# Four stages of a graph network on one core: VectorE's maxima loop turned, a ring emptied eight turns ahead, subtractions and a carry copy moved in their engines' order

**Profiler page.** How to read it: one execution, slowest core, us unless ns; L and a number is a source line. 1 busy time by engine, 2 the same in 40 slices (tenths; PEclk the granted TensorE clock), 3 DMA queues, 4 the chain that set the end, 5 groups by cost and what they waited for, 6 DMA issues and landing times. The chain is left out here.

```text
span 5721.9 us, 126440 instructions
## 1 busy us (share of the span) xinstructions
PE 4415.7 (77%) x29811; PEld 3179.5 (56%) x29812; DVE 4318.5 (75%) x7320; ACT 2936.8 (51%) x6356; POOL 3207.5 (56%) x2486
## 2 busy tenths in 40 slices
PE   1258876777658888857886688888887999999994
PEld 0246654565536666636664666777666455555552
DVE  4856653555469999966664788888888899999998
ACT  1446643566423333316663067777776555555552
POOL 0157763666557776727774277777770444444442
PEclk8589996888769888869997899999999999999997
DMA  3433332444423333323342133443442222222220
GB/s 115 165 73 88 93 88 58 116 115 117 115 61 79 79 79 80 82 59 78 89 93 73 42 77 77 77 77 78 77 76 59 67 66 65 66 66 66 65 65 25
DMA packets 386172, 455.76 MB, mean 80 GB/s; under 512 B 150616, under 2 KB 318314, under 8 KB 386001
## 3 DMA queue, kind: packets, MB, share of 16 engines
q1 hardware_dynamic: 315926, 435.08, 27.2%
q0 software_dynamic: 68640, 19.90, 5.2%
q10 hardware_dynamic: 1560, 0.18, 0.0%
HBM read 400.43 MB, written 52.05 MB: 79 GB/s over the span
## 5 line engine op out<-in xcount | busy, mean ns | idle before, releaser
L644 POOL DMA_INDIRECT work<-table,work x990 | 1210.3, 1223 | 686.0 <-issue 370.3
L1681 PE MATMUL bank<-msplit,work 125*128 125x208 bf16 x8910 | 1029.1, 270 | 104.6 <-DVE wide L1016 39.8
L629 POOL DMA_INDIRECT ring<-table,stage x660 | 798.1, 1209 | 407.7 <-issue 267.8
L1681 PEld LDWEIGHTS bank<-msplit,work 125*128 125x128 bf16 x8910 | 814.9, 104 | 158.8 <-ACT work L725 40.3
L666 POOL DMA_INDIRECT wide<-x_table,wide x495 | 611.4, 1235 | 321.1 <-issue 136.4
L690 ACT ACTIVATE wide<-wide 125x240 f32 (+2 forms) x715 | 313.1, 447 | 814.3 <-DVE wide L1039 371.6
L1457 DVE TENSOR_TENSOR_SCAN work<-work,carry,bank 128x375 f32<-128x375 f32 x600 | 563.0, 981 | 197.4 <-issue 141.5
L686 POOL TENSOR_TENSOR work<-work 125x768 f32<-125x768 f32 x200 | 364.4, 1822 | 595.6 <-ACT work L902 595.6
L1691 PE MATMUL bank<-wide 125*128 x2700 | 409.2, 199 | 345.0 <-issue 253.4
L1016 DVE TENSOR_TENSOR wide<-bank,work 125x416 f32<-125x416 f32 (+1 forms) x825 | 444.5, 543 | 276.5 <-PE bank L1681 270.0
L1691 PEld LDWEIGHTS bank<-wide 125*128 125x128 bf16 x2700 | 261.5, 99 | 589.7 <-issue 522.0
(11 more groups left out here) (259 smaller groups left out, 8544.9 us busy)
## 6 DMA issues: line engine op xcount, KB each, us to landing
wide<-S_dram SPq DMA_DIRECT2D x240, 480.0 KB, 3.5
work<-pen_dram SPq DMA_DIRECT2D x300, 187.5 KB
work<-key_dram SPq DMA_DIRECT2D x165, 281.2 KB, 3.9
work<-in_dst_flat SPq DMA_DIRECT2D x200, 183.1 KB
work<-ef_parts SPq DMA_DIRECT2D x500, 72.5 KB
S_dram<-work SPq DMA_DIRECT2D x60, 480.0 KB, 2.5
wide<-rel_dram SPq DMA_DIRECT2D x55, 468.8 KB
ef_parts<-wide SPq DMA_DIRECT2D x330, 58.6 KB
```

The lines of the kernel that those rows point to most:

```text
L629: pool.indirect_dma_start(out=ring[:, k, 0:width], out_offset=None, in_=source, in_offset=bass.IndirectOffsetOnAxis(ap=stage[:, k:k + 1].b ...
L644: pool.indirect_dma_start(out=tring[par][:, NT + k, :], out_offset=None, in_=source, in_offset=bass.IndirectOffsetOnAxis(ap=tstage[par][:, ...
L1681: ins = mm(bank[:, j % 4, c * 256:c * 256 + UW], oh[par][:, m, (2 * j + c) * P:(2 * j + c) * P + 128], parts[:, q, m, :, :].rearrange("p f ...
```

**Old kernel.**

| | us |
|---|---|
| time before, median of 3 runs | 5715.32 (5713.85 to 5719.56) |
| profiled execution, own time | 5724.02 |
| profiled execution, span | 5721.9 |
| PE busy | 4415.7 (77%) |
| DVE busy | 4318.5 (75%) |
| POOL busy | 3207.5 (56%) |
| ACT busy | 2936.8 (51%) |
| stretch of POOL's l1 gathers, first to last start | 1626.6 to 2473.8 |
| stretch of POOL's ring gathers (l3), first to last start | 3153.8 to 4284.8 |
| stretch of the scans (maxima), first to last start | 3293.8 to 4411.5 |

**Reference program.**

```python
# N = 3125 nodes, E = 103125 edges sorted by dst, 16 features, 90 relations
x = layernorm(x + gcn_gcn(x))        # two passes over the edges, stages l0a and l0b
x = layernorm(x + rgcn(x))           # stage l1: msg = (h[src] . W_rel[rel_type]) * e, summed by dst
x = layernorm(x + weighted(x))       # stage l2: x[src] * edge_probs, summed by dst
# stage l3, attention over the incoming edges of a node, per pair (i, o) of 16 x 16:
h_src = feat[src][:, :, None]
e1 = w_m * h_src                     # w_m = efeat @ W_msg + b_msg, w_a = efeat @ W_attn + b_attn
e2 = w_a * h_src
seg_max = segment_max(e2, dst)       # "the maxima"
ex = exp(e2 - seg_max[dst])
attn = ex / segment_sum(ex, dst)[dst]
ft = segment_sum(e1 * attn, dst)
return layernorm(x + ft.sum(axis=1))
```

**Change tried.** In l0b VectorE's first subtraction for the edge features moves from the head of its turn to behind the second reduction, and its second one to the turn's end; ScalarE copies the middle part of the rows ahead of the features' one. In l1 the first subtraction moves from the turn's head to behind the second product, and the second from the fourth place to the sixth. In the maxima VectorE's loop starts with a product and ends with a scan, in the same order of operations. ScalarE empties eight more turns of the ring before its first step of the maxima, and in each step copies the carry before the distances and the relu.

```diff
+AHEAD = 8
...
                     act.wait_ge(t_r1, it + (n * TURNS + 3))
                     copy(value_part(it, 1), rest).then_inc(t_mid, 1)
+                    feature_part(it, par, 1, f_s1, it + 1, f_rest, f_c1)
...
             def maxima(s, par):
                 g = groups_of(ACTE, s, 1)[0]
+                A_scan.wait(act, s + 1)
+                copy(carry[:, :, ds(g + 1, 1)], run_max[par][:, :, GE - 1:GE]).then_inc(ev("A_carry"), 1)
                 A_se.wait(act, s)
...
                 A_se.on(nc.scalar.activation(SE[par], distance_a, ACT.Relu, scale=-1.0, bias=one_col[:]))
-                A_scan.wait(act, s + 1)
-                copy(carry[:, :, ds(g + 1, 1)], run_max[par][:, :, GE - 1:GE]).then_inc(ev("A_carry"), 1)
...
-            with act.Fori(0, (TURNS - 1) // 2) as it:
+            with act.Fori(0, AHEAD) as it:
+                for part in range(PARTS - 1):
+                    empty_part(it + 1, part, src_i)
+            with act.Fori(0, (TURNS - 1 - AHEAD) // 2) as it:
...
-                            empty_part(it * 2 + (half + 1), part, src_i)
+                            empty_part(it * 2 + (half + 1 + AHEAD), part, src_i)
...
-            with act.Fori((TURNS - 1) * PARTS // 2, STEPS // 2) as it:
+            with act.Fori((TURNS - 1 - AHEAD) * PARTS // 2, STEPS // 2) as it:
...
                 def turn(it, par, half_before, before=True, ahead=True):
-                    if before:
-                        feature_rest(it - 1, 1 - par, True)
...
                     mult(it, par, 2)
                     reduce(it, par, 1)
+                    if before:
+                        feature_rest(it - 1, 1 - par, True)
...
                     if before:
                         rest2(it - 1)
-                        feature_rest(it - 1, 1 - par, False)
                     mult(it, par, 4)
                     reduce(it, par, 3)
                     reduce(it, par, 4)
+                    if before:
+                        feature_rest(it - 1, 1 - par, False)
...
                         at = turn_at(DVE, it - 2)
-                        rest1(it - 2, par, at)
...
-                        if n == 3 and split:
+                        if n == 1 and split:
+                            rest1(it - 2, par, at)
+                        if n == 5 and split:
                             rest2(it - 2, at)
...
             for s in range(2):
-                a_step(s, s, 16, groups[s], groups[s + 2])
+                a_scan(s, s, 16, groups[s])
+                a_product(s + 2, s, groups[s + 2])
+            a_scan(2, 0, 32, groups[2])
             with dve.Fori(0, STEPS // 2 - 2) as it:
-                groups, tiles = groups_of(DVE, it * 2 + 2, 4), tiles_of(DVE, it * 2, 2)
-                for sl in range(2):
-                    a_step(it * 2 + (sl + 2), sl, it * 16 + 32, groups[sl], groups[sl + 2], tiles[sl])
+                groups, tiles = groups_of(DVE, it * 2 + 3, 3), tiles_of(DVE, it * 2, 2)
+                for j in range(2):
+                    a_product(it * 2 + (j + 4), j, groups[j + 1])
+                    a_add(it * 2 + j, j, tiles[j])
+                    a_scan(it * 2 + (j + 3), 1 - j, it * 16 + 16 * (j + 2), groups[j])
```

More of the change, by code:

```diff
@@ L751, in turn @@
                         stage_turn(it + 2, par)
-                    feature_part(it, par, 1, f_s1, it + 1, f_rest, f_c1)
                     act.wait_ge(t_r1, it + (n * TURNS + 3))
                     copy(value_part(it, 1), rest).then_inc(t_mid, 1)
+                    feature_part(it, par, 1, f_s1, it + 1, f_rest, f_c1)
                     act.wait_ge(t_r2, it + (n * TURNS + 1))
@@ L1078, in te_pass @@
                 turn(TURNS - 1, 0, TURNS // 2 - 1, ahead=False)
-                feature_rest(TURNS - 1, 0, True)
                 if p == "l2":
@@ L1082, in te_pass @@
                 rest1(TURNS - 1, 0)
+                feature_rest(TURNS - 1, 0, True)
                 rest2(TURNS - 1)
@@ L1175, in turn @@
                             find(it + 1, 1 - par)
-                    if len(order) < 4 and split:
+                    if len(order) < 1 and split:
+                        rest1(it - 2, par, at)
+                    if len(order) < 5 and split:
                         rest2(it - 2, at)
@@ L1463, in a_add @@
                 A_add.on(v.tensor_tensor(Macc[:, ds(t, 1), :], bank[0:P, 6 + sl, 0:FF].unsqueeze(1), Macc[:, ds(t, 1), :], ALU.add))
[L1465 to L1471, removed]
             groups = groups_of(DVE, 0, 4)
@@ L1476, in _ @@
             for s in range(2):
-                a_step(s, s, 16, groups[s], groups[s + 2])
+                a_scan(s, s, 16, groups[s])
+                a_product(s + 2, s, groups[s + 2])
+            a_scan(2, 0, 32, groups[2])
             with dve.Fori(0, STEPS // 2 - 2) as it:
-                groups, tiles = groups_of(DVE, it * 2 + 2, 4), tiles_of(DVE, it * 2, 2)
-                for sl in range(2):
-                    a_step(it * 2 + (sl + 2), sl, it * 16 + 32, groups[sl], groups[sl + 2], tiles[sl])
[L1482 to L1486, removed]
+                groups, tiles = groups_of(DVE, it * 2 + 3, 3), tiles_of(DVE, it * 2, 2)
[3 more added lines that the diff above has]
+                    a_scan(it * 2 + (j + 3), 1 - j, it * 16 + 16 * (j + 2), groups[j])
+            group, tiles = groups_of(DVE, STEPS - 1, 1)[0], tiles_of(DVE, STEPS - 4, 4)
+            a_add(STEPS - 4, 0, tiles[0])
+            a_scan(STEPS - 1, 1, 16 * (STEPS // 2), group)
+            for s in range(1, 4):
+                a_add(STEPS - 4 + s, s % 2, tiles[s])
             A_add.wait(dve, STEPS)
```

**Predicted.** It took VectorE's wait for ScalarE's copy in l1, a chain through ScalarE in l0b, and VectorE's pauses with GpSimd's gather floor in the maxima as limits: 50 + 42 + 37 = 129 us off 5715, predicted 5588 us, range 5550 to 5635.

**After the run.** The kernel now needs 0.68% less time.

| | before | after |
|---|---|---|
| time, median of 4 runs each | 5717.44 us | 5682.24 us (5675.1 to 5686.7) |
| ratio, 95% interval | | 0.9932 (0.9921 to 0.9944) |
| profiled span | 5721.9 us | 5677.4 us |
| l0b, first to last start of the features' first subtraction | 945.9 to 1547.4: 601.5 us | 949.1 to 1550.4: 601.3 us |
| l1, first to last start of its products with the weights | 1652.0 to 2505.8: 853.8 us | 1653.5 to 2488.0: 834.5 us |

The kernel is faster by 35 us, 0.7%, where 129 us were forecast; the time lies above the range. The 44.5 us between the two spans are 19.3 us in l1, 24.8 us in l3 and nothing in l0b. That is 9 us more than the 35 us between the medians, as the profiled execution of the kernel before took 5724.0 us.

The account below looks back on a forecast made before the run.

Parts of the forecast that it names:

- l0b, 42 us forecast: In l0b, ScalarE's high copy to low copy, 5.36 us, falls to 4.5 us: 0.8 us in 55 turns, about 42 us.
- l1, 50 us forecast: In l1, moving the first subtraction removes VectorE's wait for ScalarE's high copy: about 0.95 us in some 53 turns, 50 us.
- The maxima, 37 us forecast: In the maxima, the turned loop and mainly the ring's lead end the stage near 4375 against 4413 us: 37 us.
- the rule that GpSimd sets a floor: In the maxima, twelve gathers of 1.505 us per five steps allow no step under 3.61 us.
- 4150 and 70 steps of 3.15 us: In the maxima, 660 gathers end near 4150 us with 230 steps done; 70 more at about 3.15 us end near 4375.
- turning the loop alone gives little; the ring's lead gives the rest: In the maxima, GpSimd's floor leaves the turned loop little gain; emptying ring turns ahead brings the rest of 37 us.
- Loop turned behind the scans: In VectorE's maxima loop, register loads behind a 1.88 us scan should be hidden, removing pauses of 0.98 us or more.
- The forecast's way to a slower kernel: In the maxima, ScalarE's delayed copies make steps 4.2 instead of 3.73 us, losing 140 us: 5763 us; chance of slower 0.03.

**Why the prediction was wrong.**

The kernel went from 5717 to 5682 us (ratio 0.9932). The prediction had the direction, but 129 us, 5588 us with a range of 5550 to 5635. The measured gain comes from turning VectorE's maxima loop and from the moved subtraction of l1; a good part of the first is given back by the ring's lead, and a good part of the second by a register load. The changed maxima loop is worth 51 us by itself (without the lead, 1206.5 us from the first gather to the last scan with the turned loop, 1257.9 us without it); the lead takes back 26 us of them; l1 gives 19 us; l0b gives nothing. The largest part of what is missing, 42 of the 129 us, was forecast for l0b, where a load queued behind stores held the stage: issued ahead of them, it made the changed kernel 46 us faster.

**l0b, 42 us forecast, 0 measured: this is the step that failed most.** The prediction took one chain through ScalarE (the high copy of the rows, VectorE's subtractions, the low copy) for the pace of the stage, read 5.36 us for it in one turn and put some 0.8 us a turn off it. (Its own 5.36 and 4.5 us differ by 0.86, which makes 47 us in 55 turns.) The chain did shorten as forecast, where TensorE was in time: in the changed kernel it took 4.33 us in one turn, against 5.36 before and 4.5 estimated. In the next, with TensorE late, it took 8.56 us. For a second limit stood right beside it. The queue issues the load of the destination one-hots behind six stores of features, and these wait for a copy that ScalarE makes after its own one-hots. In the turn that was followed the load lands 5.6 us after its issue, TensorE stands for 3.51 us, and its look-ups after the pause run at a granted clock of 0.50, the lower of its two levels (twelve in 2.26 us, against 1.24 us at 2.4 GHz; the stage's mean granted clock was 0.82 of full speed between 950 and 1250 us in both kernels). TensorE's waits for this load grew from 22.8 to 48.8 us in 500 us. With that load issued ahead of the stores the stage fell from 601 to 565 us in the changed kernel and to 573 us in the kernel before, so the moved subtractions bring 8 us even then. What holds the stage next was not isolated: VectorE still waited 194.6 us in 500 for the look-ups. That the two limits form a cycle over two turns is argued from the timeline and not shown; that the load's place costs 28 to 36 us is shown.

**l1, 50 us forecast, 19 measured.** The wait of 0.97 us a turn for the high copy was removed as forecast, in every turn. The term left out what had been hidden under that wait: the load of a register at the turn's head, which VectorE's queue works through while the engine has nothing to do. It showed as idle time without a releaser, 20.2 us in 45 turns, 0.45 us each. With the load moved behind two products the pause was 0.11 us, and the stage took 812.6 us instead of 834.5, which is 41 us less than before the change (853.8 us) and near the 50 us of the forecast; that kernel took 5653.2 us. The pause does not account for all: 0.97 less 0.45 us would still have left 28 us in 55 turns, and what took the other 9 was not followed.

**The maxima, 37 us forecast, 25 measured, and by another way.** Gathers at 1.51 us each came as forecast (997.7 us for 660), and so did the rule that GpSimd sets a floor and that the steps still left when it ends come on top. Two terms were off. A step of the tail took 3.29 us (carry copies at 4202.22 and 4208.81 are two steps apart) and not 3.15: 70 steps, 10 us. Two steps back to back are 6.08 us and took 6.58; 0.37 of the 0.50 us between is the pause ahead of the product that opens each trip of two steps, before which the queue loads the registers. (The forecast's own terms, 4150 and 70 steps of 3.15 us, end at 4370.5 and not near 4375.) And the split was wrong: "turning the loop alone gives little; the ring's lead gives the rest". Without the lead the turned loop takes 3.58 us a step up to the last gather (963.4 us over 269 steps), where the old one took 3.73 (1118 us over 300), and 3.33 in the 31 steps behind it: 39 and 12 us, the 51 us that were measured. Taking the lead out made the changed kernel 32 us faster (5650.3 us). Eight turns emptied ahead end the gathers 103 us earlier, but they move 40 steps from beneath the gathers to behind them, at 3.3 us each 132 us. In the trace the loss stands at the start: the second step waits 24.6 us for ScalarE, which is still emptying the ring, and 26 scans are made by 3350 us instead of 47; from 3600 to 4100 us both kernels make 276, 3.62 us a step. Worked out from these, ten and a half steps of delay are 38 us, and 40 steps in the tail at 3.29 instead of 3.62 us give 13 back: 25 us, near the 26 measured. The forecast had the numbers for this sum and did not work it out: from the first scan at 3293.8 us, 269 steps at its floor of 3.61 us and 31 at its 3.15 us end near 4363 us, ahead of the 4375 us that it gave the kernel with the lead.

**Loop turned behind the scans: right in direction, the loads not hidden whole.** The pauses without a releaser ahead of the scans, 141.5 us in the kernel before, are 3.1 us after, but 59.9 us came back ahead of the product, 0.4 us a trip of two steps. The Trainium skill, page "Perfetto Trace Analysis", section "DVE / Act Engine Instruction", says that the sequencer pushes such an instruction into a wait queue and is then ready to decode the next. The traces agree: in the changed kernel's tail the two loads of a trip start at 4200.7 and 4201.6 us, beneath two scans that run from 4200.21 to 4202.09 us, and the product behind them starts at 4202.46 us. Without the lead the scans' pauses were 3.8 us in all with the loads behind two scans, and 194.9 us with the loads behind the short sum. At the turn's head in l1 even one load showed, in a pause of 0.45 us.

**Carry copied first: not harmful, hardly useful.** The forecast's way to a slower kernel, distances and relu delaying ScalarE's copies, did not come about: a step of the tail holds at 3.29 us, and without the lead the stage took 4 us more when the carry was put back behind them.

**What to carry to other kernels.**

Before a producer is given a lead over its consumer, add up both ways: the end is the producer's end plus the consumer's steps that are then still left. Look also at who hands the work over: here ScalarE filled the lead before the first steps and then kept it, so that each step waited for a gather eight turns ahead of its need. When a wait is taken away, look at what ran under it, register loads first, and at the other engines' order of issue: a load behind stores in one queue can bind at the same pace as the chain that is shortened. Turn a loop so that its registers are loaded behind its longest instruction: here that was worth 51 us.

**What the runs showed of the hardware.**

- With a single register load at the head of VectorE's turn the engine was idle there for 0.45 us on average and 0.67 us at most; with the same load behind two products 0.11 us remained. The load itself took 300 to 317 ns in 45 turns. The Trainium skill, page "DMA: Bandwidth & Descriptors", section "Latency and other measured facts", gives a floor of about 600 ns for a tensor_load. These rows, of loads from a tile in SBUF, lie at half of that, and for this kernel the measured number is the one to use.
- In the changed kernel six stores of 58.6 KB each took 2.6 to 2.9 us to issue (1250 to 1450 us); with a load of 480 KB issued right ahead of them they took 3.7 to 4.4 us.
- In the maxima of the changed kernel 660 indirect gathers of GpSimd in a row took 1.51 us each (1.21 us and 0.30 us without a releaser), 997.7 us in all.
